# VectorE's triangle products read v1 from the copy in SBUF instead of from PSUM

## The chip, the cores and the metric

The kernel runs on all 8 NeuronCores of one Trainium2 chip. Four cores share one of the two images; each computes the front stages for its whole image and the later ones for its own rows. The metric is the device time of the slowest core in microseconds (us). Engines are named as in the profile: PE is TensorE (PEld its weight loads), DVE is VectorE, ACT is ScalarE, POOL is GpSimd, SP is SyncE.

## The reference

Four layers follow one another on x of shape (2, 64, 64, 256) in float32: a triangle attention with a feed-forward part, two attention layers over all 4096 pixels, and a deformable 3x3 convolution. The change lies in the first:

```
q, k, v1, v2 = x @ Wq, x @ Wk, x @ Wv1, x @ Wv2      # 8 heads of 32 channels
scores = einsum('bijhd,bjlhd->bijlh', q, k) / sqrt(32)
att = softmax(scores, axis=2)                        # over j
out = einsum('bijlh,bijhd,bjlhd->bilhd', att, v1, v2)
h = layer_norm(x + out @ Wo) ...
h = layer_norm(relu(h @ W1 + b1) @ W2 + b2 + h) ...
```

The sum over j has three factors. For each row i and each l, the products v1[i, j] * v2[j, l] are formed elementwise with j on the partitions, and TensorE then contracts them over j with att.

## The kernel before

`triangle_output` (from L365) makes out, the projection, both normalisations and the feed-forward part, and what the next layer needs. Its work is cut into 16 steps of four rows i (two pairs of rows; a pair of rows fills the 128 partitions, 2 x 64 values of j). A step has 16 turns: 8 chunks c of 8 values of l, and for each chunk the two pairs a. In every turn one engine forms a tile of products, 128 x (8 x 256), and TensorE then issues 8 matmuls that contract it with att (`products`, L554, matmuls L574).

Who forms the tile is written out by hand. Turns 3, 6, 9, 12 and 15 of a step are GpSimd's (L875, into W_pool, 2 slots), the other 11 are VectorE's (L821, into W, 4 slots). Over 16 steps this makes 80 and 176 tiles. Each engine goes through the turns in order and forms its tile 3 turns ahead of the turn it stands at; it waits until TensorE has used the slot (pv_done). Between the products, each engine does its part of the work behind: VectorE the statistics of both normalisations (`stats1_`, `stats2_`, `factors`) and the low parts of split operands (`x_low`), GpSimd the gains and shifts in rows (`h1`, `x1_`) and `u_low`, ScalarE all roots, normalisations and copies out of PSUM. All queues are first in, first out.

v2 lies in SBUF for the whole stage (V2). v1 of a pair is made by TensorE in `first_values` (L540, matmuls L549) in one of two banks of PSUM (V1, 2 and 6, by the parity of the step), during the step before. ScalarE copies it to SBUF (`v1_copy`, L690, activation L695) in the tile v1, which also has two halves by the parity of the step. GpSimd reads the copy. VectorE reads the bank itself, as one row of 256 repeated for the 8 values of l; it waits for v1_copied once in a step all the same (L818).

Two waits keep v1 from being overwritten too early. `first_values` of step s waits until VectorE has formed all tiles of the steps up to s - 2 (w_done) and until all earlier copies are made; `v1_copy` waits until GpSimd has formed all its tiles of the steps up to s - 2 (w_pool_done).

At the beginning of the second step (turn 16) VectorE does two operations once: L839 adds two rows, 128x256, and L841 makes w2_lo, 128x1024; all inputs of both are in SBUF.

Other lines that the text names lie in other stages: L301 (GpSimd) and L311 (VectorE) in the softmax sums at 148 us; L1226, L1252, L1290 (VectorE) and L1312 (GpSimd) in the attention layers.

Of the kernel before, what the change touches and what calls it, by code (L numbers as in the profile page):

```python
# [27 lines left out]
P = 128  # L28
B = 2
N = 64  # L30
C = 256
# [24 lines left out]
def wait(eng, sem, count):  # L56

    if count > 0:
        eng.wait_ge(sem, count)
# [305 lines left out]
def triangle_output(nc, chip, x, kept, wo, w1, b1, w2, b2, g_agg, be_agg, g_out, be_out, w_fg, w_h,  # L365
# [10 lines left out]
    psum, ident = chip.psum, chip.ident  # L376
    QUAD = 2 * PAIR
    STEPS, PAIRS = N // QUAD, N // PAIR
    LC = 8
# [4 lines left out]
    ND, NP_ = len(DVE_TURNS), len(POOL_TURNS)  # L384
# [5 lines left out]
    OVER, UP, V1, SUMS, TURNED, OUT = 0, 1, (2, 6), (3, 4), 5, 7  # L390
# [8 lines left out]
    with ExitStack() as ctx:  # L399
        def sb(name, shape, dt=F32):  # L400
            return ctx.enter_context(nc.sbuf_tensor(name, shape, dt))
# [12 lines left out]
        v1 = sb("v1", [P, 2, 2, C])  # L414
# [24 lines left out]
        cleared, transposed, xT_raised, v1_done, v1_copied, w_done, w_pool_done, pv_done, o_copied, o_transposed, o_spread = chip.sems(  # L439
            "cleared transposed xT_raised v1_done v1_copied w_done w_pool_done pv_done o_copied o_transposed o_spread")  # L440
# [7 lines left out]
        def dve_turn(n):  # L448

            return n // ND * TURNS + DVE_TURNS[n % ND]  # L450
# [4 lines left out]
        def pair_at(turn, after):  # L455

            m, rest = divmod(turn - after - TURNS - 1, TURNS // 2)
            return m if rest == 0 and 0 <= m < PAIRS else None

        def next_at(turn, after):  # L460

            for a in range(2):
                step, rest = divmod(turn - after - NEXT[a], TURNS)
                if rest == 0 and 0 <= step < STEPS - 1:
                    return 2 * (step + 1) + a
            return None
# [4 lines left out]
        with nc.Block() as block:  # L471
# [53 lines left out]
            def _(pe):  # L525
# [14 lines left out]
                def first_values(m):  # L540
                    s, a = m // 2, m % 2
                    if m == 0:
                        pe.wait_ge(wv_split, 1)
                    pe.wait_ge(xT_split, m + 1)
                    wait(pe, w_done, (s - 1) * ND)
                    wait(pe, v1_copied, m)
                    for k in range(KC):
                        for x_part, w_part in ((xT_hi, wv_hi), (xT_hi, wv_lo), (xT_lo, wv_hi)):
                            m_ = nc.tensor.matmul(psum[:, V1[s % 2], a * C:(a + 1) * C], x_part[:, k, :], w_part[:, k, :],  # L549
                                                  start=(k == 0 and x_part is xT_hi and w_part is wv_hi),  # L550
                                                  stop=(k == KC - 1 and x_part is xT_lo))
                    m_.then_inc(v1_done, 1)
# [86 lines left out]
                later = ((ATTN, attention_out), (TURN1, turn_hn), (UPWARD, upward), (DOWN, down), (TURN2, turn_xn), (PROJECT, project))  # L639
                turn_x(0)  # L640
                first_values(0)
                turn_x(1)
                first_values(1)
                for turn in ALL:
                    if turn == TURNS:
# [14 lines left out]
            def _(act):  # L660
# [29 lines left out]
                def v1_copy(m):  # L690

                    s, a = m // 2, m % 2
                    act.wait_ge(v1_done, m + 1)
                    wait(act, w_pool_done, (s - 1) * NP_)
                    nc.scalar.activation(v1[:, s % 2, a, :], psum[:, V1[s % 2], a * C:(a + 1) * C], ACT.Copy).then_inc(v1_copied, 1)  # L695

                def root1_(m):
# [46 lines left out]
                for m in range(2):  # L744
                    x_copy(m)
                    v1_copy(m)
                act.wait_ge(cleared, 1)
                for turn in ALL:
# [9 lines left out]
                    if turn % 2 == 1 and turn < MINE:  # L758
                        act.wait_ge(pv_done, turn + 1)
                        wait(act, o_transposed, n - 1)  # L760
                        s, c = divmod(n, NCH)
# [14 lines left out]
            @block.vector  # L776
            def _(dve):
                def statistics(res, stat, mv, m, done):

                    dve.wait_ge(done, 2 * m + 1)  # L780
                    nc.vector.bn_stats(stat[:], res[:])
                    dve.drain()
                    nc.vector.bn_aggr(mv[:], stat[:]).then_inc(done, 1)

                def stats1_(m):
                    dve.wait_ge(attn_done, m + 1)
                    wait(dve, x_loaded[m % XS], 16 * (m // XS))
                    wait(dve, norm1, m)
                    nc.vector.tensor_tensor(res1[:], psum[:, OUT, 0:C], x_in[:, m % XS, :], ALU.add).then_inc(stats1, 1)
                    statistics(res1, stat1, mv1, m, stats1)  # L790

                def stats2_(m):
                    dve.wait_ge(ffn_done, m + 1)
                    dve.wait_ge(h1_steps, 2 * m + 2)
                    wait(dve, norm2, m)
                    nc.vector.tensor_tensor(res2[:], psum[:, OUT, C:2 * C], h1b[:], ALU.add).then_inc(stats2, 1)
                    statistics(res2, stat2, mv2, m, stats2)

                def factors(sd, rs, off, mv, rooted, m, done):

                    dve.wait_ge(rooted, m + 1)
                    nc.vector.reciprocal(rs[:], sd[:]).then_inc(done, 1)
                    dve.wait_ge(done, 2 * m + 1)
                    nc.vector.tensor_scalar(off[:], mv[:, 0:1], rs[:], -1.0, ALU.mult, ALU.mult).then_inc(done, 1)

                def factors1_(m):
                    factors(sd1, rs1, off1, mv1, root1, m, factors1)

                def factors2_(m):
                    factors(sd2, rs2, off2, mv2, root2, m, factors2)  # L810

                def product(turn):
                    s, z = divmod(turn, TURNS)
                    c, a = divmod(z, 2)
                    w = s * ND + DVE_TURNS.index(z)
                    if z == DVE_TURNS[0]:
                        dve.wait_ge(v1_copied, 2 * (s + 1))
                    if w >= WS:  # L818
                        dve.wait_ge(pv_done, dve_turn(w - WS) + 1)

                    nc.vector.tensor_tensor(W[:, w % WS], V2[:, c * LC:(c + 1) * LC, :],  # L821
                                            psum[:, V1[s % 2], None, a * C:(a + 1) * C].broadcast_to([P, LC, C]),
                                            ALU.mult).then_inc(w_done, 1)

                def x_low(m):
                    dve.wait_ge(xT_raised, m + 1)
                    nc.vector.tensor_tensor(xT_lo[:], psum[:, OVER, 0:C].rearrange("p (k n) -> p k n", k=KC),
                                            xT_hi[:].bitcast(F32), ALU.subtract).then_inc(xT_split, 1)

                later = ((STATS1, stats1_), (FACTORS1, factors1_), (STATS2, stats2_), (FACTORS2, factors2_))  # L830
                dve.wait_ge(wv_raised, 1)
                nc.vector.tensor_tensor(wv_lo[:], wv_sb[:], wv_hi[:].bitcast(F32), ALU.subtract).then_inc(wv_split, 1)
                for m in range(2):
                    x_low(m)
                nc.vector.memset(eps[:], 1e-5).then_inc(cleared, 1)
                for turn in range(-DVE_AHEAD, ALL.stop):
                    if turn == TURNS:
                        dve.wait_ge(weights, 16 * NWEIGHTS)
                        nc.vector.tensor_tensor(shift1_row[:], shift1_row[:], b2_row, ALU.add).then_inc(b2_added, 1)  # L839
                        dve.wait_ge(w2_raised, 1)  # L840
                        nc.vector.tensor_tensor(w2_lo[:], w2_sb[:], w2_hi[:].bitcast(F32), ALU.subtract).then_inc(w2_split, 1)  # L841
                    if turn + DVE_AHEAD < MINE and (turn + DVE_AHEAD) % TURNS in DVE_TURNS:
                        product(turn + DVE_AHEAD)
                    if turn >= 0 and (m := next_at(turn, X_LOW)) is not None:
                        x_low(m)
                    for after, work in later:
                        if (m := pair_at(turn, after)) is not None:
                            work(m)
# [1259 lines left out]
```

## Time and profile before

| | |
|---|---|
| median of 3 runs | 1897.0 us (1894.7 to 1910.5) |
| profiled execution, span of the slowest core (core 5) | 1881.7 us |
| spans of all cores in it | 1851.4 to 1881.7 us |
| TensorE busy | 1636.6 us, 87% |
| VectorE busy | 1297.3 us, 69% |
| ScalarE busy | 1049.6 us, 56% |
| GpSimd busy | 740.4 us, 39% |
| first and last start of L821 | 189.7 and 778.5 us |
| first and last start of L875 | 189.8 and 782.3 us |

The profile is of one execution, on its slowest core. The span runs from that core's first to its last instruction; the time of a run also holds what lies around it. An own time of the profiled execution is not listed beside the runs. A duration of an instruction holds the time for which it stands still for something that is no semaphore. An engine's busy time is the time covered by its instructions, so overlapping starts count once.

### The profile page before, as it was taken

The numbers are of one execution on the slowest core, as the hardware profiler recorded it, in microseconds if no ns is written. First come the engines' busy times: TensorE is split into PE (matmuls) and PEld (weight loads), VectorE is DVE, ScalarE is ACT, GpSimd is POOL, SyncE is SP. The second block draws the span as 40 slices with busy tenths as digits, with TensorE's granted clock in tenths as the row PEclk, the third lists the DMA queues.
The fourth block names the chain that finished last, engine by engine and source line by source line (L and its number), as shares of the span: only waits on it lengthen the run. The fifth ranks groups of instructions, "written<-read, shape, count | busy, mean of one in ns | idle before, by whom it ended". The sixth has DMA issues, their size and how long they took to land. (4 is left out here: it accounts for less than half of the span.)

```text
span 1881.7 us, 36666 instructions; the slowest of 8 cores (1851.4 to 1881.7 us)
## 1 busy us (share of the span) xinstructions
PE 1636.6 (87%) x14078; PEld 1373.0 (73%) x14078; DVE 1297.3 (69%) x1892; ACT 1049.6 (56%) x2580; POOL 740.4 (39%) x404
## 2 busy tenths in 40 slices
PE   6995799999999999948999999999986899954564
PEld 6882467777777777636999999999975799933453
DVE  2337999899989898627776677667445768426654
ACT  4664457666766666645556555555656465623332
POOL 1001869999999999834000000000003300015542
PEclk9997889999999999977999999999987799977887
DMA  3226301111111111034400000000056111257773
GB/s 79 68 59 215 73 27 31 40 43 40 31 40 43 40 32 34 19 91 143 145 22 25 25 3 22 25 25 1 13 144 181 37 45 26 57 142 239 243 233 114
DMA packets 105484, 137.18 MB, mean 73 GB/s; under 512 B 19495, under 2 KB 86073, under 8 KB 105305
## 3 DMA queue, kind: packets, MB, share of 16 engines
q1 hardware_dynamic: 92329, 87.46, 16.3%
q0 software_dynamic: 12976, 47.32, 8.0%
q8 instruction: 114, 1.87, 0.4%
q14 instruction: 65, 0.53, 0.1%
HBM read 87.42 MB, written 47.32 MB: 72 GB/s over the span
## 5 line engine op out<-in xcount | busy, mean ns | idle before, releaser
L821 DVE TENSOR_TENSOR W<-V,psum 128x2048 f32<-128x2048 f32 x176 | 454.3, 2638 | 2.1 <-ACT v L695 2.1
L875 POOL TENSOR_TENSOR W_pool<-V,v 128x2048 f32<-128x2048 f32 x80 | 424.1, 5320 | 35.1 <-ACT v L695 32.6
L1117 PE MATMUL psum<-attention_V_hi,attention_e_hi 128*128 128x258 f32 x1024 | 293.9, 287 | 4.7 <-DVE attention_y L1248 2.9
L1121 PE MATMUL psum<-attention_V_hi,attention_e_lo 128*128 128x258 f32 x1024 | 289.9, 283 | 0.0
L1119 PE MATMUL psum<-attention_V_lo,attention_e_hi 128*128 128x256 f32 x1024 | 288.2, 281 | 0.0
L1184 ACT ACTIVATE attention_e<-psum 128x512 f32<-128x512 f32 x256 | 153.3, 599 | 192.3 <-PE psum L1071 192.2
L1290 DVE TENSOR_TENSOR attention_e_lo<-attention_e,attention_e_hi 128x512 fp32r<-128x512 f32 x256 | 175.4, 689 | 121.8 <-ACT attention_e_hi L1185 118.6
L1328 POOL MEMSET window_K<- 2x4096 f32 x1 | 3.5, 3507 | 555.2 <-POOLq L2033 555.2
L574 PE MATMUL psum<-W,att 128*32 128x256 f32 x2816 | 200.1, 406 | 12.8 <-DVE W L821 12.7
L1117 PEld LDWEIGHTS psum<-attention_V_hi,attention_e_hi 128*128 128x128 f32 x1024 | 194.4, 190 | 17.1 <-DVE attention_e_lo L1290 5.9
L1119 PEld LDWEIGHTS psum<-attention_V_lo,attention_e_hi 128*128 128x128 f32 x1024 | 195.1, 191 | 9.9
L1121 PEld LDWEIGHTS psum<-attention_V_hi,attention_e_lo 128*128 128x128 f32 x1024 | 194.3, 190 | 0.0
L1204 DVE TENSOR_REDUCE attention_tops<-psum 128x1 f32<-128x512 f32 x256 | 163.8, 686 | 26.1 <-PE psum L1054 25.5
L574 PEld LDWEIGHTS psum<-W,att 128*32 128x32 f32 x2816 | 138.7, 191 | 44.7 <-issue 24.9
L765 ACT ACTIVATE o<-psum,inverse_sums 128x256 f32<-128x256 f32 x256 | 110.7, 488 | 88.3 <-PE psum L574 88.2
L1185 ACT ACTIVATE attention_e_hi<-psum 128x512 fp32r<-128x512 f32 x256 | 152.4, 595 | 0.0
L682 ACT ACTIVATE OT<-psum 32x64 f32<-32x64 f32 x512 | 109.5, 214 | 76.5 <-PE psum L584 69.4
L1976 PE MATMUL psum<-dcn_w,dcn_bT 128*128 128x256 f32 x288 | 90.9, 446 | 33.4 <-ACT dcn_bT L1952 18.4
L1919 DVE SCALAR_TENSOR_TENSOR dcn_blend<-dcn_pix,weight,dcn_blend 128x256 f32<-128x256 f32 x216 | 97.8, 510 | 32.2 <-issue 17.4
L1117 PE MATMUL psum<-window_V_hi,window_e_hi 128*128 128x258 f32 x384 | 110.3, 287 | 1.5 <-DVE window_e_lo L1290 1.2
L1121 PE MATMUL psum<-window_V_hi,window_e_lo 128*128 128x258 f32 x384 | 109.3, 285 | 0.0
L1119 PE MATMUL psum<-window_V_lo,window_e_hi 128*128 128x256 f32 x384 | 108.9, 284 | 0.0
(260 smaller groups left out, 3525.3 us busy)
## 6 DMA issues: line engine op xcount, KB each, us to landing
corners_dram<-attention_zeros SPq DMA_DIRECT2D x19, 512.0 KB
e_dram<-S SPq DMA_DIRECT2D x16, 512.0 KB, 5.7
att<-e_dram SPq DMA_DIRECT2D x64, 128.0 KB, 2.7
x_in<-in_x_dram SPq DMA_DIRECT2D x32, 128.0 KB, 2.1
x_in<-in_x_dram SPq DMA_DIRECT2D x64, 64.0 KB, 2.4
x_row<-in_x_dram SPq DMA_DIRECT2D x32, 128.0 KB, 2.1
x_dram<-x SPq DMA_DIRECT2D x32, 128.0 KB, 2.0
h_dram<-h_out SPq DMA_DIRECT2D x32, 128.0 KB, 2.0
```

Source lines behind the costliest of these rows:

```text
L574: m_ = nc.tensor.matmul(psum[32 * q:32 * q + QUAD * HEADS, SUMS[c % 2], g * C:(g + 1) * C], heads[:, :, c * LC + l], slot[:, l, :], start= ...
L682: m_ = nc.scalar.activation(OT[rows_, s % 2, :, :, c * LC:(c + 1) * LC], own, ACT.Copy)
L765: m_ = nc.scalar.activation(o[:, n % 2, g * C:(g + 1) * C], psum[:, SUMS[n % 2], g * C:(g + 1) * C], ACT.Copy, scale=inverse[:, s, c, g:g ...
L821: nc.vector.tensor_tensor(W[:, w % WS], V2[:, c * LC:(c + 1) * LC, :], psum[:, V1[s % 2], None, a * C:(a + 1) * C].broadcast_to([P, LC, C] ...
L875: nc.gpsimd.tensor_tensor(W_pool[:, w % WP], V2[:, c * LC:(c + 1) * LC, :], v1[:, s % 2, a, None, :].broadcast_to([P, LC, C]), ALU.mult).t ...
L1117: nc.tensor.matmul(psum[:, j, 0:C + 2], e_hi[:, k % RING, part], V_hi[:, k, :], start=first, stop=False)
L1119: nc.tensor.matmul(psum[:, j, 0:C], e_hi[:, k % RING, part], V_lo[:, k, :], start=False, stop=False)
L1121: m = nc.tensor.matmul(psum[:, j, 0:C + 2], e_lo[:, k % RING, part], V_hi[:, k, :], start=False, stop=final)
L1184: nc.scalar.activation(e[:, k % RING, :], psum[:, 4 + k % 2, :], ACT.Exp, scale=scale)
L1185: nc.scalar.activation(e_hi[:, k % RING, :], psum[:, 4 + k % 2, :], ACT.Exp, scale=scale).then_inc(raised, 1)
L1204: nc.vector.tensor_reduce(tops[:, j, c:c + 1], psum[:, bank, :], AX.X, ALU.max).then_inc(unit_free, 1)
L1290: nc.vector.tensor_tensor(e_lo[:, k % RING, :], e[:, k % RING, :], e_hi[:, k % RING, :].bitcast(F32), ALU.subtract).then_inc(split, 1)
```

## The change

VectorE's product takes its second input from the tile v1 in SBUF, which GpSimd's product reads already. The wait for VectorE's older products, which kept TensorE from overwriting the bank, moves to ScalarE's copy, which now is what VectorE's reading must be ahead of.

```diff
@@ first_values, TensorE
                     pe.wait_ge(xT_split, m + 1)
-                    wait(pe, w_done, (s - 1) * ND)
                     wait(pe, v1_copied, m)
@@ v1_copy, ScalarE
                     wait(act, w_pool_done, (s - 1) * NP_)
+                    wait(act, w_done, (s - 1) * ND)
                     nc.scalar.activation(v1[:, s % 2, a, :], psum[:, V1[s % 2], a * C:(a + 1) * C], ACT.Copy).then_inc(v1_copied, 1)
@@ product, VectorE
                     nc.vector.tensor_tensor(W[:, w % WS], V2[:, c * LC:(c + 1) * LC, :],
-                                            psum[:, V1[s % 2], None, a * C:(a + 1) * C].broadcast_to([P, LC, C]),
+                                            v1[:, s % 2, a, None, :].broadcast_to([P, LC, C]),
                                             ALU.mult).then_inc(w_done, 1)
```

## Rows read from the trace of the kernel before

**Rows 1.** The page: span, busy time of each engine, and two rows of slices (tenths).

```profile
span 1881.7 us, 36666 instructions; the slowest of 8 cores (1851.4 to 1881.7 us)
...
PE 1636.6 (87%) x14078; PEld 1373.0 (73%) x14078; DVE 1297.3 (69%) x1892; ACT 1049.6 (56%) x2580; POOL 740.4 (39%) x404
...
DVE  2337999899989898627776677667445768426654
...
POOL 1001869999999999834000000000003300015542
```

**Rows 2.** Table of stretches, slowest core: busy us (instructions) by engine, clock, DMA share, GB/s.

```profile
270.00:430.00 160.00, 156.97 (x1666) 122.45 (x1658) 147.31 (x145) 106.72 (x349) 152.27 (x66) 1.00 0.13 39
...
190.00:795.00 605.00, 576.24 (x6142) 445.19 (x6142) 548.45 (x504) 390.79 (x1270) 555.59 (x227) 0.98 0.13 38
```

**Rows 3.** Waits, 185 to 795 us: engine, line, for whom: total, times, longest us.

```profile
PEld psum L574 <- DVE W L821: 15.4, 15, 8.4
...
PE psum L574 <- DVE W L821: 12.7, 7, 8.0
```

**Rows 4.** Line L549: what ended its engine's waits; line L695: duration min/median/max.

```profile
  DVE x_rowT_lo L827: 6.0, 5
...
L695 ACT ACTIVATE v<-psum x32: 366/396/412, 186.3 to 735.9; 128x256 f32<-128x256 f32 x32
```

**Rows 5.** Groups by line, VectorE: count, busy us, mean ns, idle before it.

```profile
L821 DVE TENSOR_TENSOR W<-V,psum 128x2048 f32<-128x2048 f32 x176 | 454.3, 2638 | 2.1 <-ACT v L695 2.1
...
L1252 DVE TENSOR_TENSOR attention_y<-attention_y,attention_x_in 128x256 f32<-128x256 f32 x16 | 6.0, 418 | 0.0
...
L311 DVE TENSOR_TENSOR S<-S,psum 128x2048 f32<-128x2048 f32 x6 | 13.4, 2281 | 0.5 <-PEq L171 0.5
...
L1226 DVE TENSOR_TENSOR window_x_in<-psum,window_x_in 128x256 f32<-128x256 f32 x12 | 4.8, 421 | 1.3 <-PE psum L1067 0.7
```

**Rows 6.** Groups by line, GpSimd.

```profile
L875 POOL TENSOR_TENSOR W_pool<-V,v 128x2048 f32<-128x2048 f32 x80 | 424.1, 5320 | 35.1 <-ACT v L695 32.6 <-PE psum L574 2.5
...
L301 POOL TENSOR_TENSOR S<-S,top 128x2048 f32<-128x2048 f32 x2 | 9.1, 4549 | 137.1 <-POOLq L171 137.1
```

**Rows 7.** Timeline of VectorE, 223 to 240 us: start, us, line, operation.

```profile
225.81 3.56 DVE L839 TENSOR_TENSOR shift_row<-shift_row,x 128x256 f32<-128x256 f32 x1
...
229.29 5.52 DVE L841 TENSOR_TENSOR w_lo<-w_sb,w_hi 128x1024 fp32r<-128x1024 f32 x1
```

**Rows 8.** Timeline of GpSimd, the same stretch.

```profile
218.19 10.90 POOL L875 TENSOR_TENSOR W_pool<-V,v 128x2048 f32<-128x2048 f32 x2
...
229.24 4.50 POOL L875 TENSOR_TENSOR W_pool<-V,v 128x2048 f32<-128x2048 f32 x1 [0.15 <-PE psum L574]
```

**Rows 9.** Line L839 on core 3: duration min/median/max ns, first and last start.

```profile
L839 DVE TENSOR_TENSOR shift_row<-shift_row,x x1: 9102/9102/9102, 226.7 to 226.7; 128x256 f32<-128x256 f32 x1
```

**Rows 10.** Lines L1312 and L1290 around 1475 us, and L1290 from 1300 us.

```profile
L1312 POOL TENSOR_TENSOR window_V_lo<-window_v_raw,window_V_hi x4: 1177/1628/1631, 1474.1 to 1478.5; 128x512 fp32r<-128x512 f32 x4
...
L1290 DVE TENSOR_TENSOR window_e_lo<-window_e,window_e_hi x3: 1449/1549/1653, 1474.4 to 1477.4; 128x512 fp32r<-128x512 f32 x3
...
L1290 DVE TENSOR_TENSOR attention_e_lo<-attention_e,attention_e_hi x24: 684/692/694, 1300.1 to 1339.2; 128x512 fp32r<-128x512 f32 x24
```

**Rows 11.** Timelines of GpSimd and VectorE, 147.9 to 158 us.

```profile
148.16 9.06 POOL L301 TENSOR_TENSOR S<-S,top 128x2048 f32<-128x2048 f32 x2 [137.11 <-POOLq L171]
...
148.09 11.08 DVE L311 TENSOR_TENSOR S<-S,psum 128x2048 f32<-128x2048 f32 x5 [0.53 <-PEq L171]
```

**Rows 12.** Table of stretches: behind the early stall.

```profile
230.00:235.00 5.00, 0.00 (x0) 0.00 (x0) 5.00 (x2) 1.27 (x1) 3.73 (x1) 0.74 0.00 0
...
235.00:240.00 5.00, 2.93 (x20) 1.52 (x20) 4.97 (x4) 0.00 (x0) 0.00 (x0) 0.50 0.00 0
...
240.00:250.00 10.00, 9.07 (x85) 6.29 (x84) 9.88 (x10) 5.82 (x19) 3.31 (x3) 0.70 0.05 16
...
250.00:260.00 10.00, 9.49 (x96) 7.59 (x100) 8.43 (x9) 5.55 (x19) 7.29 (x3) 1.00 0.04 13
```

## The prediction

> **What bounds the kernel now.** I read the page's busy line and slices first, then the table of stretches, the groups by line, the waits, and last the timelines of VectorE and GpSimd. The busy line and the slices show that the products run in slices 4 to 16, where VectorE and GpSimd are both near full at once [rows 1]. In the table of stretches the 605 us from 190 to 795 hold TensorE busy for 576.2 us at a granted clock of 0.98, GpSimd for 555.6 us and VectorE for 548.5 us; in a quiet part of it (270 to 430) TensorE is busy for 157.0 of 160 us [rows 2]. So TensorE sets the pace there, and GpSimd and VectorE are 5 to 9% behind it, each running all the time beside the other. TensorE's waits for W are small: 12.7 us at the matmuls and 15.4 us at the weight loads, of which the longest single ones (8.0 and 8.4 us) are one early stall [rows 3]. The reader is to see here that this stage can lose a great deal if the two product engines stop overlapping, and can gain at most those few waits.
>
> **The change, part by part.**
>
> *The two waits.* The wait on w_done leaves TensorE's queue and goes to ScalarE's. It asks for the products of the step before last. ScalarE comes to that v1 copy only after it has seen TensorE finish turn 3 or more of the step before, and so all products of older steps: it is satisfied when it is reached, and nothing queues behind it. Neither was it felt on TensorE: the v1 matmuls (L549) waited for x_rowT_lo, not for W, and the copy itself stays 0.4 us long [rows 4]. I cost both at nothing; if the cover were gone, ScalarE would hold back the copies of o and with them TensorE. No instruction, DMA or buffer is added or taken away, and VectorE's wait for v1_copied was there before.
>
> *The operand.* 176 VectorE products of 128x2048 now take both inputs from SBUF. Today one costs 2638 ns in the mean, 454.3 us in all. A multiply-like operation of that size whose second input is in PSUM costs 2281 ns where nothing else presses (L311). At 256 elements a form with both inputs in SBUF takes 418 ns (L1252) and one with an input in PSUM 421 ns (L1226) [rows 5]. So the place of the operand by itself is worth nothing that matters, and for a product alone I take 2.28 us: 176 x 2.28 = 401 us.
>
> *What stands beside it.* GpSimd's 80 products read V2 and v1 from SBUF, 5320 ns each and 424.1 us together; the same size takes 4549 ns where it ran in another stage (L301) [rows 6]. Does a VectorE operation with two SBUF inputs run beside them? The trace has three places.
>
> First, at 225.8 us VectorE's L839 (128x256, both inputs in SBUF) took 3.56 us instead of the 0.42 us of its form. GpSimd's two products that began at 218.19 ended at 218.19 + 10.90 = 229.09; L839 ended at 225.81 + 3.56 = 229.37, 0.28 us behind. The next, L841 (128x1024, both in SBUF), began at 229.29 and took 5.52 us, to 234.81; GpSimd's product had begun just before it, at 229.24, and ended at 233.74, 1.07 us earlier [rows 7, 8]. Both stood still until GpSimd was done, and then ran at 1.04 to 1.09 ns an element (1.07 / 1024, 0.28 / 256). On core 3 the same L839 took 9.1 us: it was passed over once more [rows 9].
>
> Second, around 1475 us L1290 (two SBUF inputs) meets GpSimd's L1312. VectorE's operation takes 1449 to 1653 ns instead of 692, and GpSimd's 1628 ns (median) instead of 1177 [rows 10]. So GpSimd waits too, and both queues advance at about 1.6 us a pair, against 1.18 + 0.55 = 1.73 us if each followed the other (0.55 being 512 elements at 1.07 ns): the sum less some 7%.
>
> Third, the control: at 148 us GpSimd's L301 (two SBUF inputs) runs beside five of VectorE's L311 (one input in PSUM, one in SBUF), 9.06 us for two and 11.08 us for five. That is 2.22 us for each of VectorE's, 1.08 ns an element, as fast as the other two ran once they were let through [rows 11]. That is the pattern of the product as it is today; the change turns it into the pattern of the first two places.
>
> So the stage gets a new bound: GpSimd's work and VectorE's products one after the other.
>
> *The sum.* All GpSimd work in the stretch reads SBUF (products, h1, u_low, x1): 555.6 us [rows 2]. With VectorE's products at 2.28 us that is 555.6 + 401 = 957 us. Behind GpSimd's last operation of that kind the stretch now has some 7 us (the last product starts at 782 and lasts 5 us), so 964 us against 605: +359 us. On the profiled execution's span of 1881.7 us that gives 2241 us. The median of the runs is 1897.0, 15.3 us over that span; the same 15.3 us on top gives **2256 us**.
>
> *The bounds.* From below: products that wait have their start hidden, so 2048 x 1.04 ns = 2.13 us, 375 us in all; GpSimd's products at L301's price, 80 x 4.55 = 364 us, and its other work as today, 555.6 - 424.1 = 131.5 us. Sum 871, with the end 878: +273 us, 2170. From above: VectorE's products as long as today, 454.3 + 555.6 = 1010, with the end 1017: +412 us, 2309. On top comes time in which neither of the two runs such work: VectorE's other operations in the stretch are 548.5 - 454.3 = 94 us, some 6 us in each of the 16 steps; if GpSimd stands still during half of them, 47 us more, 2356. I keep GpSimd's work at today's length because the trace does not show what lengthens it from 4.55 to 5.32 us; I take 2.28 for VectorE, as L311 is the nearest row in size, and a waiting product hides its start but not the rest.
>
> The Trainium skill, page "SBUF — State Buffer", section "Who interferes with whom", says that a VectorE instruction with two SBUF inputs contends with a GpSimd instruction that reads SBUF, and that the second to come waits for the whole of the first. By that rule taken strictly, each at its undisturbed length, an estimate is 401 + 364 + 131.5 + 7 = 904 us for the stretch and 2196 us for the kernel. The trace agrees that the second waits [rows 7, 8], and shows in the pairs about 7% less than the strict sum [rows 10].
>
> *What is late next.* TensorE would be busy for 576 of some 964 us, so it waits for W and W_pool in every step; ScalarE waits behind it. Loads and stores have more room than today. A step of four rows goes from 37.5 us (600 / 16) to about 60.
>
> **The rivals.**
>
> *The two engines exclude each other only in part.* The rows that show the wait are of 256 to 1024 elements and of plain rows; here the second input is one row of 256 read eight times. If half of each product could run beside GpSimd's work, 200 us of the 957 would be saved: 2056 us. For it speaks the saving of 7% in the pairs; against it that L841, with 1024 elements, waited to the end [rows 7, 8, 10].
>
> *TensorE's clock falls as well.* With TensorE idle in every step its granted clock may go to the lower level (1.2 GHz). At 230 to 235 us it ran nothing, and the clock was 0.74, then 0.50 and 0.70 in the stretches behind; it was back at 1.00 from 250 [rows 12]. At half the clock its 576 us would become 1152, over the 964 of the sum: 2256 + 188 = 2444 us. Against it speaks that it came back as soon as TensorE was busy, and that TensorE at half speed would be busy without a break. I expect dips that hide under the wait, as TensorE has slack.
>
> *No exclusion, no change.* If a row read again and again does not count as a second input from SBUF, the products run beside GpSimd at 2.28 us. VectorE saves 454 - 401 = 53 us in a stage where TensorE is 98% busy: 1897 us, within 1%.
>
> *Faster, the other side.* The same, and TensorE's waits for W vanish: 15.4 us at most, 1882 us. It decides only if the products do not wait for GpSimd at all; the three places speak against it [rows 7 to 11]. The Trainium skill, page "VectorE: DVE Perf Modes", section "The TRN2 errata — SBUF-src ops pay a fixed extra latency per instruction", prices the fixed part of a VectorE operation out of SBUF at 58 cycles and out of PSUM at 120; by that an estimate is 65 ns less for each product, 11 us in all, and TensorE's pace unmoved. The trace does not show it: 418 and 421 ns [rows 5].
>
> **How the numbers follow.** Exclusion as summed (2170 to 2356): 0.85. Exclusion and a low clock or long pauses of both engines (above 2356): 0.06. Partial exclusion (about 2056): 0.05. No exclusion and no change: 0.03. Faster: 0.01. The range of 2150 to 2350 takes in the bounds of the first, a little wider below for the 7% and cut at 2350 above; it leaves out the rest. A difference of 1% is about what a measurement of this kernel can tell from none: faster 0.01, same 0.03, slower 0.96, which are the last case, the one before it, and all the others.
>
> **What would show it.** In the profile after: the products of L821 with a mean well over 2.6 us (their row holds the wait; up to 7 us where they sit through a GpSimd product), L875 over 5.3 us, the busy times of VectorE and GpSimd in the stage still near full while TensorE's falls to about 60%, waits of TensorE for W and W_pool in the hundreds of us, and a step of about 60 us. The stages behind 800 us keep their lengths. If L821 falls to 2.3 us and the step stays at 37.5 us, the exclusion was wrong; if the step is about 48 us, it was partial; if the granted clock in the stage is below 0.8 and TensorE is still busy throughout, the clock decided. What would make the number wrong with the mechanism right is the length of GpSimd's work and the time in which neither engine holds the other up.

## The result, and the profile after

The changed kernel takes 2246 us in the median (2214 to 2349 over 4 runs) against 1896 us: a ratio of 1.179, with a 95% interval of 1.167 to 1.191. In both kernels an execution now and then shows one die at a lower clock and some per cent longer; the ratio leaves those out, and the times of single executions named below are undisturbed ones. The profiled execution took 2235 us, 1.8 us over the span of its slowest core, which is now core 7; the profiled execution of the kernel before took 1883 us, 1.6 us over its span. From one to the other it is 352 us.

The page of the changed kernel, its counterpart to [rows 1]:

```profile
span 2233.3 us, 36666 instructions; the slowest of 8 cores (2187.3 to 2233.3 us)
...
PE 1723.2 (77%) x14078; PEld 1408.7 (63%) x14078; DVE 1590.0 (71%) x1892; ACT 1054.4 (47%) x2580; POOL 961.2 (43%) x404
...
DVE  2357899889899899988935777676773567743664
...
POOL 1014697888786787888864000000000050003453
```

The instructions are the same in number. VectorE has 293 us more busy time and GpSimd 221 us, although neither got any work: their rows now hold waiting.

The table of stretches of the changed kernel (length; busy PE, PEld, DVE, ACT, POOL with their instructions; granted clock; DMA share; GB/s). The first row answers to the 605 us of [rows 2]; the second is all that comes behind:

```profile
190.00:1142.00 952.00, 662.96 (x6100) 482.12 (x6099) 842.22 (x501) 389.92 (x1251) 773.41 (x223) 0.83 0.09 24
1142.00:2233.00 1091.00, 910.39 (x6140) 806.89 (x6136) 671.61 (x1307) 563.33 (x1125) 172.31 (x171) 0.91 0.28 87
```

And what comes behind, in the kernel before:

```profile
795.00:1881.00 1086.00, 910.84 (x6088) 807.96 (x6088) 672.50 (x1305) 557.34 (x1106) 169.12 (x167) 0.90 0.29 87
```

The stage of the products grew by 347 us (952 against 605), everything else by 5 us. In the stage TensorE now works 70% of the time (663 of 952 us); before it was 95% (576 of 605 us), and it set the pace.

The groups by line of the changed kernel (count, busy us, mean ns, idle before it), which answer to [rows 5, 6]:

```profile
L821 DVE TENSOR_TENSOR W<-V,v 128x2048 f32<-128x2048 f32 x176 | 751.4, 4308 | 2.1 <-ACT v L695 2.1
...
L875 POOL TENSOR_TENSOR W_pool<-V,v 128x2048 f32<-128x2048 f32 x80 | 464.2, 5815 | 50.1 <-ACT v L695 32.8 <-PE psum L573 17.3
L855 POOL TENSOR_TENSOR h1b<-h1b,shift_row 128x256 f32<-128x256 f32 x32 | 91.8, 2868 | 2.5
...
L880 POOL TENSOR_TENSOR uT_lo<-uT,uT_hi 128x512 fp32r<-128x512 f32 x32 | 67.6, 2113 | 10.3 <-ACT uT_hi L732 10.3
```

Shortest, median and longest of the two product lines:

```profile
L821 DVE TENSOR_TENSOR W<-V,v x176: 2256/2902/13722, 191.7 to 1126.1; 128x2048 f32<-128x2048 f32 x176
...
L875 POOL TENSOR_TENSOR W_pool<-V,v x80: 4493/5170/15696, 191.8 to 1134.2; 128x2048 f32<-128x2048 f32 x80
```

The means hide two kinds. VectorE's shortest product takes 2.26 us, about as before; its longest takes 13.7 us. What a long one is made of is seen in a piece of the timeline. VectorE of the changed kernel (start, us, line, operation):

```profile
603.31 13.46 DVE L821 TENSOR_TENSOR W<-V,v 128x2048 f32<-128x2048 f32 x3
...
622.89 9.80 DVE L821 TENSOR_TENSOR W<-V,v 128x2048 f32<-128x2048 f32 x1
```

GpSimd over the same time:

```profile
606.56 7.11 POOL L875 TENSOR_TENSOR W_pool<-V,v 128x2048 f32<-128x2048 f32 x1
...
618.54 12.00 POOL L875 TENSOR_TENSOR W_pool<-V,v 128x2048 f32<-128x2048 f32 x2
```

GpSimd's two products end at 618.54 + 12.00 = 630.54. The VectorE product that began at 622.89 ends at 632.69, 2.15 us later: it stood for 7.65 us and then ran for the 2.13 us that the lower bound of the prediction had for a waiting product. The first of GpSimd's two was done at 625.7 (it took 7.16 us): VectorE was passed over between the two. The other way round, GpSimd's product at 606.56 took 7.11 us: VectorE's second product of the three ran until 609.18, and the 4.49 us from there to 613.67 are the time of GpSimd's shortest product.

Laying all rows of L821 and of GpSimd's TENSOR_TENSOR in the stage over one another on core 7: they add up to 758 and 780 us, and at least one of the two has such a row during 920 of the 947 us from the first product to the end of the last. So both have one for 758 + 780 - 920 = 618 us; if the two never advance together, one of them stood and waited all that time. Only 27 us of the stage belong to neither. On this reading the stage is these two engines one after the other.

### The profile page after: what moved, and what is told of

The parts are those of the page before. It is cut to its first block and busy times, and to the rows that moved or that the text cites. A ratio compares the mean times of both kernels' runs of the same rounds, so it can differ in the third digit from the quotient of the medians.

```text
span 2233.3 us, 36666 instructions; the slowest of 8 cores (2187.3 to 2233.3 us)
## 1 busy us (share of the span) xinstructions
PE 1723.2 (77%) x14078; PEld 1408.7 (63%) x14078; DVE 1590.0 (71%) x1892; ACT 1054.4 (47%) x2580; POOL 961.2 (43%) x404
## 5 line engine op out<-in xcount | busy, mean ns | idle before, releaser
L821 DVE TENSOR_TENSOR W<-V,v 128x2048 f32<-128x2048 f32 x176 | 751.4, 4308 | 2.1 <-ACT v L695 2.1
L875 POOL TENSOR_TENSOR W_pool<-V,v 128x2048 f32<-128x2048 f32 x80 | 464.2, 5815 | 50.1 <-ACT v L695 32.8
L573 PE MATMUL psum<-W,att 128*32 128x256 f32 x2816 | 230.8, 455 | 59.7 <-DVE W L821 54.8
L1290 DVE TENSOR_TENSOR attention_e_lo<-attention_e,attention_e_hi 128x512 fp32r<-128x512 f32 x256 | 175.3, 689 | 121.3 <-ACT attention_e_hi L1185 121.1
L614 PE MATMUL psum<-w_hi,uT_hi 128*128 128x256 f32 x128 | 49.2, 384 | 122.3 <-POOL uT_lo L880 88.1
L573 PE MATMUL psum<-W_pool,att 128*32 128x256 f32 x1280 | 102.8, 438 | 23.8 <-POOL W_pool L875 23.8
L614 PEld LDWEIGHTS psum<-w_hi,uT_hi 128*128 128x128 f32 x128 | 32.8, 256 | 137.0 <-POOL uT_lo L880 101.4
```

Of the source, the lines that this page charges most:

```text
L573: m_ = nc.tensor.matmul(psum[32 * q:32 * q + QUAD * HEADS, SUMS[c % 2], g * C:(g + 1) * C], heads[:, :, c * LC + l], slot[:, l, :], start= ...
L875: nc.gpsimd.tensor_tensor(W_pool[:, w % WP], V2[:, c * LC:(c + 1) * LC, :], v1[:, s % 2, a, None, :].broadcast_to([P, LC, C]), ALU.mult).t ...
L1290: nc.vector.tensor_tensor(e_lo[:, k % RING, :], e[:, k % RING, :], e_hi[:, k % RING, :].bitcast(F32), ALU.subtract).then_inc(split, 1)
```

## The experiments

**Theory.** GpSimd's reads of SBUF and VectorE's products with two inputs in SBUF exclude each other; nothing else in the change has a price. **Rivals.** The moved wait; a row of 256 read eight times out of SBUF that is slow by itself; any GpSimd instruction excluding, reads or not; partial exclusion.

**The wait alone.** On the kernel before:

```diff
                     wait(act, w_pool_done, (s - 1) * NP_)
+                    wait(act, w_done, (s - 1) * ND)
```

> The kernel before with the wait on w_done added in front of ScalarE's copy of v1 and kept on TensorE; VectorE still reads PSUM. Theory (the two engines take turns at SBUF, and nothing else in the change has a price): 1896 us within 10 us, step 37.5 us, L821 2.64 us. Rival 'the moved wait': ScalarE stands behind VectorE's products, so most of the 350 us of the change appear here, above 2100 us.

Measured 1877 us against 1879 us of the kernel before on the same chip, ratio 0.999 (0.995 to 1.002). The added wait is free on the kernel before, which leaves the operand; a run below (e9_no_reads) has both waits as the change has them and loses nothing either.

**GpSimd writes but does not read, with both operands of v1.** In the changed kernel and in the kernel before, GpSimd's product becomes a fill:

```diff
-                    nc.gpsimd.tensor_tensor(W_pool[:, w % WP], V2[:, c * LC:(c + 1) * LC, :],
-                                            v1[:, s % 2, a, None, :].broadcast_to([P, LC, C]), ALU.mult).then_inc(w_pool_done, 1)
+                    nc.gpsimd.memset(W_pool[:, w % WP], 0.0).then_inc(w_pool_done, 1)
```

> The changed kernel with GpSimd's 80 products left out: in each one's place GpSimd fills the slot W_pool with zeros, so it writes and reads nothing there. h1, u_low and x1 stay. Theory (GpSimd's reads and VectorE's second SBUF input exclude each other): L821 falls from 4.2 to about 2.6 us in the mean, step near 37.5 us, kernel 1890 to 1930 us. Rival 'slow operand' (a row read eight times out of SBUF costs 4.2 us by itself): 11 x 4.2 + 6 = 52 us a step, about 2130 us. Rival 'any GpSimd instruction excludes, a writing one too': fills of about 1.9 us each (twice the 0.95 us of the 128x1024 fill), 80 x 1.9 + 131 + 401 = 684 us for the stage, about 1980 us.

> The kernel before with the same edit: GpSimd fills W_pool with zeros instead of forming its products, VectorE reads v1 from PSUM. It is the base for the run of the changed kernel with that edit. All theories: TensorE sets the pace, 1880 to 1900 us. It also shows whether GpSimd's reading lengthens VectorE's products of before: 2.3 us if so, 2.6 us if not.

Out of PSUM the ratio is 0.999 (0.994 to 1.003), out of SBUF 1.056 (1.045 to 1.068; 1961 and 1971 us in single executions). So more than two thirds of the loss are gone with GpSimd's products, but more stays than the 1890 to 1930 us that the theory had allowed. By its size alone (1980 us) the third rival would have it. The rows speak against it. Groups by line with v1 in SBUF:

```profile
L821 DVE TENSOR_TENSOR W<-V,v 128x2048 f32<-128x2048 f32 x176 | 487.9, 2820 | 2.1 <-ACT v L695 2.1
...
L875 POOL MEMSET W_pool<- 128x2048 f32 x80 | 157.2, 1980 | 58.0 <-ACT v L695 32.2 <-PE psum L573 25.8
L855 POOL TENSOR_TENSOR h1b<-h1b,shift_row 128x256 f32<-128x256 f32 x32 | 129.3, 4040 | 2.5
```

and the same with v1 in PSUM:

```profile
L821 DVE TENSOR_TENSOR W<-V,psum 128x2048 f32<-128x2048 f32 x176 | 452.6, 2630 | 2.1 <-ACT v L695 2.1
...
L875 POOL MEMSET W_pool<- 128x2048 f32 x80 | 164.0, 2063 | 57.4 <-ACT v L695 32.2 <-PE psum L574 25.2
...
L855 POOL TENSOR_TENSOR h1b<-h1b,shift_row 128x256 f32<-128x256 f32 x32 | 30.3, 946 | 2.5
```

VectorE's products out of PSUM take 2630 ns here and 2638 beside GpSimd's products, so GpSimd's reading does not lengthen those. The fills are not longer beside SBUF products (1980 against 2063 ns), and 27 of the 80 lie nine tenths or more inside a single one. What grew is the second step of h1: from 0.95 to 4.04 us. Its longest on GpSimd's timeline:

```profile
510.91 8.47 POOL L855 TENSOR_TENSOR h1b<-h1b,shift_row 128x256 f32<-128x256 f32 x1
```

and VectorE's at that time:

```profile
510.57 8.22 DVE L821 TENSOR_TENSOR W<-V,v 128x2048 f32<-128x2048 f32 x3
```

An operation of 0.73 us sat through three products in a row (they end at 518.79, it ends at 519.38). h1, u_low and x1 are links of the chain of operations behind the attention, and TensorE waits for u_low there:

```profile
PE psum L614 <- POOL uT_lo L879: 70.2, 28, 4.1
```

70 us, against 1.0 us at the same place in the kernel before. The theory's 1890 to 1930 us had left out that these operations, by waiting, delay the chain and TensorE with it.

**No reads by GpSimd at all.** On top of the fill, the operations of h1, x1 and u_low become fills too:

```diff
-                    nc.gpsimd.tensor_tensor(dst, src[:], gain[:], ALU.mult).then_inc(steps, 1)
+                    nc.gpsimd.memset(dst, 0.0).then_inc(steps, 1)
...
-                    nc.gpsimd.tensor_tensor(dst, dst, shift[:], ALU.add).then_inc(steps, 1)
+                    nc.gpsimd.memset(dst, 0.5).then_inc(steps, 1)
...
-                    nc.gpsimd.tensor_tensor(uT_lo[:], uT[:], uT_hi[:].bitcast(F32), ALU.subtract).then_inc(u_split, 1)
+                    nc.gpsimd.memset(uT_lo[:].bitcast(F32), 0.0).then_inc(u_split, 1)
```

> As e2_writes_sbuf (VectorE's products read v1 from SBUF, GpSimd fills W_pool instead of forming products), and GpSimd's h1, x1 and u_low are left out too: in their place it writes constants. So GpSimd reads no SBUF in this stage. Theory (GpSimd's reads exclude VectorE's two-input products, its writes do not; the 100 us by which e2_writes_sbuf was over e3_writes_psum were h1, x1 and u_low waiting behind VectorE's products): the step falls from 44 to 37.5 us, the kernel to 1880 us. Rival 'any GpSimd instruction excludes': as e2_writes_sbuf, 1960 to 1980 us. Rival 'slow operand': at or above e2_writes_sbuf.

Measured 1870 us, ratio 0.999 (0.996 to 1.001). VectorE's group by line:

```profile
L821 DVE TENSOR_TENSOR W<-V,v 128x2048 f32<-128x2048 f32 x176 | 457.6, 2655 | 2.1 <-ACT v L695 2.1
```

The same operand from SBUF costs nothing when GpSimd only writes: 2655 ns, and 2630 ns out of PSUM. That ends the slow operand and the rival of any GpSimd instruction, and shows that GpSimd has to read for the two to exclude each other.

**One read instead of two.** On the changed kernel:

```diff
-                    nc.gpsimd.tensor_tensor(W_pool[:, w % WP], V2[:, c * LC:(c + 1) * LC, :],
-                                            v1[:, s % 2, a, None, :].broadcast_to([P, LC, C]), ALU.mult).then_inc(w_pool_done, 1)
+                    nc.gpsimd.tensor_copy(W_pool[:, w % WP], V2[:, c * LC:(c + 1) * LC, :]).then_inc(w_pool_done, 1)
```

> The changed kernel with GpSimd's products left out and a copy of the same part of V2 into W_pool in their place: one input from SBUF instead of two, 128x2048. h1, u_low and x1 stay. Theory (any GpSimd instruction that reads SBUF excludes, one input is enough): copies and VectorE's products lie one after the other in the trace, each copy's row is lengthened by waiting, and the kernel takes 100 us or more beyond e2_writes_sbuf (1961), 2050 to 2150 us. Rival (only two inputs on both sides exclude): copies lie inside VectorE's products as the fills did, 1960 to 1990 us.

Measured 2054 us in the profiled execution. The copy's group, and one copy that waited:

```profile
L875 POOL COPY W_pool<-V 128x2048 f32<-128x2048 f32 x80 | 235.6, 2956 | 56.2 <-ACT v L695 33.0 <-PE psum L573 23.2
...
528.36 4.71 POOL L875 COPY W_pool<-V 128x2048 f32<-128x2048 f32 x1
```

A free copy takes 1.9 us, about as long as a fill, but 22 of the 80 take 3.8 to 6.9 us, and only one of the 80 lies that far inside a single product, where 27 fills did. The time is in the range that the theory gave, 2050 to 2150 us. One input read by GpSimd is enough.

**Half of the products.** On the changed kernel, with both waits kept:

```diff
-                                            v1[:, s % 2, a, None, :].broadcast_to([P, LC, C]),
+                                            (v1[:, s % 2, a, None, :] if w % 2 else bank).broadcast_to([P, LC, C]),
```

Here bank is the view of PSUM as before.

> Every second VectorE product reads v1 from SBUF (88 of 176), the others from PSUM; both waits on w_done are there. Theory: GpSimd's 555 us and 88 x 2.28 = 201 us one after the other, 756 us and 7 at the end against 605: +158 us, about 2055 us; the products out of PSUM run beside GpSimd. Rival 'slow operand': 88 x 1.6 us more on VectorE, 548 + 141 = 689 us, about 1985 us. Rival 'partial exclusion': half of the 158, 1975 us.

Measured 2143 us in the profiled execution, 88 us above the theory's number and further from both rivals. This is one execution, and the spans of its cores go from 2080 to 2141 us, so part of the 88 us may be its spread. Its two forms of L823 (L821 in the other kernels):

```profile
L823 DVE TENSOR_TENSOR W<-V,v 128x2048 f32<-128x2048 f32 x88 | 470.6, 5348 | 0.0
L823 DVE TENSOR_TENSOR W<-V,psum 128x2048 f32<-128x2048 f32 x88 | 224.5, 2551 | 2.1 <-ACT v L696 2.1
```

The products out of PSUM are not touched, those out of SBUF wait some 3 us each in the mean. So the mechanism holds per instruction. The expectation had let the PSUM products run beside GpSimd's work; but they stand in VectorE's queue behind the ones that wait, and 470.6 + 224.5 us of products alone fill 695 of the stage's 834 us. That this is where the excess comes from is read from the rows and was not tested.

**All products on VectorE,** out of SBUF and out of PSUM, on either kernel:

```diff
-    POOL_TURNS = (3, 6, 9, 12, 15)
+    POOL_TURNS = ()
```

> The changed kernel with all 16 turns of a step on VectorE (256 products out of SBUF), GpSimd forms none. Theory (turns at SBUF): 256 x 2.6 = 666 us and GpSimd's 131 us of h1, x1 and u_low one after the other, about 800 us for the stage against 944 in the changed kernel: 2090 us, faster than the changed kernel although GpSimd helps less. Rival 'slow operand' (4.2 us each): 1075 + 94 us, about 2460 us.

> The kernel before with all 16 turns on VectorE (256 products out of PSUM). Theory: 256 x 2.63 + 94 us of other VectorE work = 767 us for the stage, about 2050 us; within some 50 us below e5_all_sbuf, as only the small GpSimd operations are left to take turns with. Rival 'slow operand': 400 us below e5_all_sbuf.

Out of SBUF 2077 us (ratio 1.110, 1.106 to 1.115), out of PSUM 2004 us in the profiled execution. The products of the two, and GpSimd's second step of h1 with v1 in SBUF:

```profile
L821 DVE TENSOR_TENSOR W<-V,v 128x2048 f32<-128x2048 f32 x256 | 699.4, 2780 | 6.1 <-PE psum L573 3.4 <-ACT v L695 2.1 <-issue 0.5
...
L821 DVE TENSOR_TENSOR W<-V,psum 128x2048 f32<-128x2048 f32 x256 | 634.7, 2531 | 2.8 <-ACT v L695 2.1 <-issue 0.5 <-PE psum L574 0.2
...
L855 POOL TENSOR_TENSOR h1b<-h1b,shift_row 128x256 f32<-128x256 f32 x32 | 100.7, 3147 | 2.5
```

With v1 in SBUF the kernel gets some 150 us faster when GpSimd's products are taken from it: single executions fall from 2214 and 2235 us to 2072 and 2082. Between these two runs the place of v1 is worth some 75 us, where it is worth some 350 with GpSimd's products. The expectation had said at most some 50, because it put the kernel out of PSUM at 2050 us and not at 2004: its products take 2.53 us instead of 2.63.

**The two early operations on GpSimd.** In the kernel before, L839 and L841 have two SBUF inputs and waited [rows 7, 8]. They move to GpSimd's queue, at the same turn:

```diff
-                        nc.vector.tensor_tensor(shift1_row[:], shift1_row[:], b2_row, ALU.add).then_inc(b2_added, 1)
-                        dve.wait_ge(w2_raised, 1)
-                        nc.vector.tensor_tensor(w2_lo[:], w2_sb[:], w2_hi[:].bitcast(F32), ALU.subtract).then_inc(w2_split, 1)
...
+                        nc.gpsimd.tensor_tensor(shift1_row[:], shift1_row[:], b2_row, ALU.add).then_inc(b2_added, 1)
+                        pool.wait_ge(w2_raised, 1)
+                        nc.gpsimd.tensor_tensor(w2_lo[:], w2_sb[:], w2_hi[:].bitcast(F32), ALU.subtract).then_inc(w2_split, 1)
```

> The kernel before with its two VectorE operations that have both inputs in SBUF (L839, L841) done by GpSimd instead, at the same turn. Theory: they no longer wait for GpSimd's products, the early stall of TensorE (8 us) goes, GpSimd gets some 3 us more: 5 to 10 us less than before, 0.3 to 0.5%. Otherwise: no change.

The products of this run, from first to last:

```profile
L821 DVE TENSOR_TENSOR W<-V,psum x176: 2225/2642/3070, 189.1 to 770.5; 128x2048 f32<-128x2048 f32 x176
```

581.4 us from the first start to the last, against 588.8 before (189.7 to 778.5, on the same core): the early stall is gone from the trace. The time of the runs doesn't show it: ratio 0.999 (0.995 to 1.004). A gain of 0.4% lies inside that interval, so whether the 5 to 10 us that were expected are gained stays open.

**What lengthens a product in the kernel before.** Six of the eight matmuls of each turn are left out:

```diff
-                    for l in range(LC):
+                    for l in range(2):
                         q, g = l % 4, l // 4
```

> The kernel before with 2 of the 8 matmuls of each turn; the other 6 are left out, so TensorE reads a quarter of W and W_pool. It asks why a product takes 2.6 us in this stage where 2.28 us (L311) and 4.55 us (L301) were expected. If TensorE's reading beside them lengthens them: L821 falls to 2.3 us and L875 to 4.6 us, the stage to about 500 us and the kernel to some 1785 us. If the two lengthen each other: L821 stays at 2.6 us, L875 at 5.3 us, the stage ends at GpSimd's 555 us, about 1840 us.

Measured 1810 us, ratio 0.966 (0.957 to 0.975). Its product lines:

```profile
L821 DVE TENSOR_TENSOR W<-V,psum 128x2048 f32<-128x2048 f32 x176 | 393.6, 2276 | 2.1 <-ACT v L695 2.1
...
L875 POOL TENSOR_TENSOR W_pool<-V,v 128x2048 f32<-128x2048 f32 x80 | 371.4, 4653 | 34.4 <-ACT v L695 32.8 <-PE psum L574 1.6
```

VectorE's product falls from 2638 to 2276 ns, GpSimd's from 5320 to 4653: nearly the prices of L311 and L301, 2281 and 4549 [rows 5, 6]. The work of TensorE beside them lengthens both. The time came out 25 us above the expected 1785: the stage took 532 us from the first product to the end of the last, where about 500 were expected. GpSimd is busy for 310 of 330 us in the quiet part; what holds it up for the rest was not looked into.

## Why the prediction was right, and where it was not

*The mechanism* was right: L839, L841 and L1290 with L1312 [rows 7 to 10] were the change in small, and L301 beside L311 [rows 11] was its absence. The 350 us appear in the stage that was named, and vanish when GpSimd stops reading (e9_no_reads).

*The two waits at nothing*: right, by e1_wait and by e9_no_reads, which has them as the change has them.

*The place of the operand by itself worth nothing*: right, 2655 against 2630 ns. By the Trainium skill, page "VectorE: DVE Perf Modes", section "The TRN2 errata — SBUF-src ops pay a fixed extra latency per instruction", a product out of SBUF would have an estimated 65 ns less; measured are 25 ns more, in the mean over 176 products each.

*The sum* of 964 us for the stretch against 952 measured: near, but both of its large terms were off, in opposite directions, so that it is as near as 12 us is luck. VectorE's products were put at 2.28 us, 401 us; the 31 of them that met no GpSimd operation, or one for less than 0.05 us, take 2.49 us in the mean, which for 176 makes an estimated 438. GpSimd's work was kept at today's 555.6 us; if the two never advance together, 920 - 438 = 482 us are left for it. The likely cause is one that the prediction left open, TensorE's part in the lengths (e10_few_matmuls): with TensorE at 70% instead of 95% of the stage, GpSimd's operations shorten towards their own length, and VectorE's are still above it. That was not tested on the changed kernel. Time of neither engine was 27 us, where the prediction had 0 in its sum (beyond the 7 us at the end) and 47 in its bound. The 15.3 us that were added for what lies around the span were mostly the spread of the runs: around the profiled execution of before it is 1.6 us. So +359 stands against +352. One reading ahead of the sum was off, without weight in it: in busy time GpSimd and VectorE were 4 and 5% behind TensorE (555.6 and 548.5 against 576.2 us), not 5 to 9%.

*The strict rule* of the Trainium skill, page "SBUF — State Buffer", section "Who interferes with whom", gave 2196 us with the undisturbed lengths; 2246 were measured. The rule that the second waits for the first is what the trace shows, and e2_writes_sbuf against e9_no_reads agrees with that section of the Trainium skill that only a GpSimd instruction that reads is in the way. That it waits for one instruction is not what the rows show: 7.65 us behind two products of GpSimd, 8.47 us behind three of VectorE.

*The length of a waiting product* failed: "up to 7 us" was said; 44 of the 176 on core 7 are over 5 us and the longest has 13.7.

*What is late next* failed in its step: "waits of TensorE for W and W_pool in the hundreds of us". The waits of the changed kernel, 185 to 1150 us (engine, line, for whom: total, times, longest):

```profile
PE psum L614 <- POOL uT_lo L880: 87.4, 23, 10.2
...
PE psum L548 <- DVE x_rowT_lo L827: 72.7, 13, 9.5
...
PE psum L573 <- DVE W L821: 54.8, 15, 7.8
...
PE psum L573 <- POOL W_pool L875: 23.8, 12, 8.7
```

For the products TensorE waits 54.8 + 23.8 = 79 us, not hundreds; the slots of W and W_pool probably cover the rest of the turn-taking. For the small operations that share a queue with the products (u_low on GpSimd, x_low on VectorE) it waits twice as long, 87.4 + 72.7 = 160 us. The step is about 59 us (947 / 16), as forecast.

*The clock* fell to 0.83 in the stage and TensorE's busy time rose from 576 to 663 us (70% of the stage and not about 60%), but the dips lie under the waiting: the two engines cover 920 of the 947 us without it. The rival of 2444 us did not come, and neither did partial exclusion, which would have left the stage at some 760 us.

## What to carry to other kernels

Before an operand of a VectorE operation is moved from PSUM to SBUF, look whether GpSimd reads SBUF at that time: two engines that shared 37.5 us of a step then need 59. In a trace the sign is an operation with two SBUF inputs that takes as long as the rest of a GpSimd instruction and its own run behind it; such a pair names the mechanism before anything is changed. The size is less sure: here both engines' lengths moved once TensorE had less to do beside them. Where the two must take turns, count the small operations in both queues as delays of the chains that they belong to, and not as engine time alone.

## What was not expected of the hardware

The turn does not always pass on after one instruction. VectorE was passed over between two GpSimd products that lay back to back (7.65 us of standing), and GpSimd between three VectorE products (8.47 us for an operation of 0.73 us); in the changed kernel one GpSimd product stood behind five VectorE products and took 15.7 us. At 1475 us of the kernel before the two had alternated [rows 10], and in the stretch shown above GpSimd's second step of h1 came in between two VectorE products that lay back to back (it ended at 606.62 us, the second of them at 609.18). What decides it was not tried.

TensorE's work beside them lengthens the products: with a quarter of the matmuls that read W and W_pool, VectorE's product takes 2276 instead of 2638 ns and GpSimd's 4653 instead of 5320. VectorE's products out of SBUF are lengthened too (2655 ns in e9_no_reads) and GpSimd's operands are all in SBUF here, so PSUM alone is not the place. Whether it is TensorE's reading of the same tiles or its activity as such is open.

A GpSimd fill and a GpSimd copy of 128x2048 both take 1.8 to 1.9 us when free; only the copy waits for VectorE (e9_no_reads, e8_oneread_sbuf).
